# A first filter layer on 32 rows of TensorE instead of 128

## The diff under test

Two allocations get 32 partitions in place of 128. All products that read them whole (`w_f1[:, :]` with a slice of `attr`) now contract over 32 rows, and the two memsets of the set-up cover 32 partitions. Rows 21 to 31 still hold zeros in `w_f1` and ones in `attr`. Nothing else is edited.

```diff
+Z_ROWS = 32
...
-        w_f1 = sb("w_f1", [LANES, F])
+        w_f1 = sb("w_f1", [Z_ROWS, F])
...
-        attr = sb("attr", [LANES, 2, PAIR])
+        attr = sb("attr", [Z_ROWS, 2, PAIR])
```

## The program it belongs to

```python
h = relu(layernorm(x)) @ W_in2f.T
Wij = smu(edge_attr @ W_f1.T + b_f1) @ W_f2.T + b_f2   # edge_attr: 400000 x 20
x_ij = h[dst] * Wij * edge_weight[:, None]
agg = segment_sum(x_ij, src, 12500)
out = x + smu(agg @ W_o1.T + b_o1) @ W_o2.T + b_o2
```

## Baseline

| | |
|---|---|
| time, median of 3 | 4219.36 us (4214.02 to 4221.28) |
| profiled execution: time, span | 4218.67 us, 4216.9 us |
| busy: TensorE products | 3551.0 us (84%) |
| busy: TensorE weight loads | 2871.3 us (68%) |
| busy: VectorE | 3525.1 us (84%) |
| busy: GpSimd | 3057.9 us (73%) |
| busy: ScalarE | 1945.1 us (46%) |
| granted TensorE clock, mean | 0.974 of full |
| chain that ended last | GpSimd 29%, issue 24%, DMA 19%, VectorE 17%, TensorE 8% |

### Profiler output for the unedited kernel

The page is one execution under the profiler, slowest core; times in us unless marked ns, Lnnn a source line. Parts: engine busy times, 40 slices in busy tenths (PEclk is TensorE's granted clock), DMA queues, the critical chain, the costliest instruction groups (busy, mean ns, idle before and its releaser), DMA issues.

```text
span 4216.9 us, 115104 instructions
## 1 busy us (share of the span) xinstructions
PE 3551.0 (84%) x32414; PEld 2871.3 (68%) x32414; DVE 3525.1 (84%) x13469; ACT 1945.1 (46%) x5733; POOL 3057.9 (73%) x3173
## 2 busy tenths in 40 slices
PE   6777678888888888888888888888999999888988
PEld 4565456666666666766666766667777887767876
DVE  7878778888888888888887988888888998878977
ACT  4576444444444444444444444444444444433423
POOL 4777777777777777777777777777777777766733
PEclk9999989999999999999999999999999999999999
DMA  7577666777765555556565656566666767656757
GB/s 208 148 185 192 154 150 188 185 190 184 189 169 161 159 162 162 167 160 164 157 163 158 169 161 160 160 164 172 187 191 189 202 192 185 179 168 178 207 166 207
DMA packets 460267, 736.95 MB, mean 175 GB/s; under 512 B 87920, under 2 KB 256218, under 8 KB 459856
## 3 DMA queue, kind: packets, MB, share of 16 engines
q1 hardware_dynamic: 292886, 461.84, 45.4%
q0 software_dynamic: 100000, 206.60, 14.2%
q10 hardware_dynamic: 67098, 65.08, 4.8%
HBM read 465.36 MB, written 267.82 MB: 174 GB/s over the span
## 4 chain that ended last, share of the span: by engine, by line
POOL 29%; issue 24%; DMA 19%; DVE 17%; PE 8%; ACT 1%; POOLq 1%; DVEq 0%; ACTq 0%; SPq 0%
POOL sorted_rows L549 29%; DMA sorted_rows<-msg,row_idx 18%; DVE product L931 4%; PE p_seg L1166 4%; DVE msg L923 3%; DVE seg_hot L957 2%; PE p_z L1115 2%; DVE act L905 2%; DVE pick L909 1%; DVE onehot L915 1%; PE p_w L1121 1%; DVE place_max L929 1%; ACT gelu L674 1%; DMA seg<-sorted_rows 1%; DVE row_idx L942 1%
## 5 line engine op out<-in xcount | busy, mean ns | idle before, releaser
L549 POOL DMA_INDIRECT sorted_rows<-msg,row_idx x3125 | 3015.0, 965 | 1056.4 <-issue 918.2
L1121 PE MATMUL p_w<-w_f,act 128*128 128x128 f32 x6272 | 900.0, 288 | 354.5 <-ACT p_w L692 352.8
L1166 PE MATMUL p_seg<-seg_hot,seg 128*128 128x112 f32 x8288 | 1077.9, 281 | 73.0 <-DVE agg L970 60.2
L1166 PEld LDWEIGHTS p_seg<-seg_hot,seg 128*128 128x128 f32 x8288 | 1018.5, 198 | 90.0 <-issue 77.9
L1121 PEld LDWEIGHTS p_w<-w_f,act 128*128 128x128 f32 x6272 | 781.7, 196 | 396.9 <-issue 395.6
L685 ACT ACTIVATE hg<-p_h,weight 128x128 f32<-128x128 f32 x3136 | 894.7, 370 | 332.4 <-PE p_h L1132 292.3
L1115 PE MATMUL p_z<-attr,w_f 128*128 128x512 f32 x1568 | 842.5, 620 | 16.2 <-DVE act L905 11.0
L931 DVE CUSTOM_DVE_ANT_0 product<-onehot,p_pos,start_at 128x112 bf16<-128x112 bf16 x3136 | 845.7, 324 | 0.0
L678 ACT ACTIVATE msg<-node_p 128x4 f32 (+1 forms) x784 | 166.7, 213 | 1352.2 <-DMA sorted_rows<-msg,row_idx 1351.4
L1138 PEld LDWEIGHTS p_pos<-onehot,not_before 128*128 128x128 bf16 x3136 | 192.9, 97 | 744.2 <-issue 641.8
L674 ACT ACTIVATE gelu<-p_z 128x512 f32<-128x512 f32 x784 | 463.1, 591 | 445.0 <-PE p_z L1115 441.3
(11 more groups left out here) (109 smaller groups left out, 1777.7 us busy)
## 6 DMA issues: line engine op xcount, KB each, us to landing
seg<-sorted_rows SPq DMA_DIRECT2D x560, 322.5 KB
ends<-ends SPq DMA_DIRECT2D x392, 256.0 KB
seg<-sorted_rows SPq DMA_DIRECT2D x112, 516.0 KB
sorted_rows<-msg,row_idx POOLq DMA_INDIRECT x3125
sorted_rows<-zero_rows ACTq DMA_DIRECT2D x336, 129.0 KB
win<-h SPq DMA_DIRECT2D x392, 96.0 KB
attr<-in_attrT SPq DMA_DIRECT2D x392, 80.0 KB
seg<-sorted_rows SPq DMA_DIRECT2D x56, 387.0 KB
```

The source lines that it names most:

```text
L549: pool.indirect_dma_start(out=sorted_rows[:, :], out_offset=bass.IndirectOffsetOnAxis(ap=row_idx[:, slot, k:k + 1], axis=0), in_=msg[:, sl ...
L1121: last = pe.matmul(p_w[v][:, k, :], act1[:, v, k * LANES:(k + 1) * LANES], w_f2[:, :], start=False, stop=(k == TILES_U - 1), skip_group_ch ...
L1166: last = pe.matmul(out, seg[:, it.slot, l * it.tiles + k, 0:F], seg_hot[:, it.slot, l * it.tiles + k, :], start=(k == 0), stop=(k == it.ti ...
```

## Timing with the edit

The kernel needs nearly the same time, 0.41% more.

The changed kernel takes 4234.19 us (median of 10 runs, 4226.26 to 4246.73) and the kernel before, run beside it, 4216.57 us (4211.65 to 4221.51). The ratio is 1.0041, 95% interval 1.0029 to 1.0052: 17.6 us slower.

What follows compares the result with a forecast made beforehand. GpSimd's scattered stores were taken as the bound: 3125 at a pitch of 1.266 us are 3956 us of the 4217 us span. With the first layer's product unchanged, the forecast was 4220 us, range 4206 to 4250 us.

Steps and rivals of the forecast that it cites:

- likeliest case: Whole kernel: the first layer's product is as long as before and the time the same, 4220 us; within 0.2%: chance 0.65.
- The product is as long as before: First layer on TensorE: still 512 columns in two passes, 1568 products of 595 ns median, not shortened by fewer rows.
- GpSimd's pitch hides it up to 3600 us: Scattered stores, one per 1.266 us, set the pace; even 0.2 us won per unit on TensorE would not show.
- The way to the other side: TensorE's array emptied twice per unit between 32-row and 128-row products, weight loads not overlapping: 21 us, 4241 us; slower: chance 0.25.
- 71 units: Units after 3600 us, from 283 scattered stores up to 4000 us, said to run partly off GpSimd's bound.
- the chance of 0.25 for slower: Whole kernel: chance given to a slower time, beside 0.65 for within 0.2% and 0.10 for faster.
- the assumed 0.3 us: TensorE, per unit: assumed cost of emptying the array and of weight loads that no longer overlap.
- A fall of the granted clock is unlikely: Granted clock, 0.97 to 0.99 before: a fall would cost more than the emptied array, but was held unlikely.

## Afterwards

### Why the prediction was nearly right in time and wrong in its likeliest case

**The main cause.** A product of 32 rows between products of 128 rows holds up the weight loads at both of its ends. Before the change the first layer's load started 16 ns after the last product in front, and after it 203 ns. TensorE's sequence for one unit grew from 4.66 to 4.94 us, by 0.18 us in the first layer and 0.10 us in the counts behind it. This costs time only in the last 84 of 784 units, where the work runs from the bucket sum over the first layer and the Gelu to VectorE and no longer waits for GpSimd: from the 701st unit's first layer to the last one it took 499.3 us before and 520.2 us after. With 32 rows in those units alone the kernel took 4228.07 us against 4209.68 us, as much longer as with 32 rows everywhere (17.6 us). That the change of rows costs time by itself is shown by a product of one column put before an unchanged 128-row first layer in those units: with 32 rows in it the kernel took 4221.80 us, with 128 rows 4213.47 us, 8.3 us apart at clocks of 0.975 and 0.976. The change comes between 64 rows, which had the long sequence, and 65 rows, which had the short one. The Trainium skill, page "TensorEngine Tiling (Array Packing)", section Key Properties, says that changing the tiling mode drains TensorE. The late start of the load agrees with that, and the traces give the price: 0.19 us for the pair of changes around a small product, 0.28 us for the pair around the first layer.

**"The product is as long as before."** This is the step that failed. The forecast took the 595 ns per pass as untouched, since the columns are the same. The streaming did stay (587 against 592 ns at the shortest), but the product was costed alone and not with what overlaps it: the two passes take 1.05 us of the sequence in place of 0.87 us, and the first of them is recorded with 692 ns in place of 608 ns. The counts behind, which the forecast left out, take 0.10 us more.

**"GpSimd's pitch hides it up to 3600 us."** Right. The forecast held that the scattered stores, one every 1.266 us, set the pace up to there. At 3600 us both kernels were equally far, and with 32 rows in the first 700 units alone the time was 4211.27 us against 4209.68 us, no measurable loss, with TensorE 198 us busier over the run (3749.4 against 3551.0 us).

**The way to the other side**, an emptied array and weight loads that no longer overlap, was named and priced at an assumed 0.3 us per unit over 71 units, 21 us, 4241 us. That is what happened: 0.28 us in the sequence over 84 units. The 71 units were counted from the stores up to 4000 us alone; 53 more stores, 13 units, come after. The median steps grew by less than 0.28 us: the long ones from 6.24 to 6.41 us, because the counts are not on their path, and the short ones from 4.80 to 4.94 us, because VectorE had bound them before (4.66 us of TensorE in a step of 4.80 us). It should have been the likeliest case: the chance of 0.25 for slower was too small, while the range of 4206 to 4250 us held the time. That the assumed 0.3 us lay so near was luck: no row of the kernel before shows it.

**"A fall of the granted clock is unlikely."** Wrong, and its share of the loss is not isolated. The mean fell from 0.974 to 0.948, that is from 5% to 10% of the time at the lower of its two levels (1.2 against 2.4 GHz). Most of this lies in the first 1200 us (0.97 to 0.89), where GpSimd hid it. But from 3580 to 4080 us, where nothing hides it, the clock was 0.94 against 0.96, and with 32 rows in the last rounds alone 0.93. With 65 rows the sequence and the short steps of 4.80 us were those of 128 rows, and still the kernel was 5 us slower than before (ratio 1.0013, interval 1.0004 to 1.0021), at a clock of 0.960 over the run and 0.94 in the last rounds. So some 5 us of the 17.6 us may come from few rows by way of the clock there. The rest fits the median steps: 42 units at 0.17 us and 42 at 0.14 us are 13 us. This split is worked out, not isolated by a run, and one run speaks for a smaller part of the row change: 64 rows had the long sequence too and lost only 10.2 us.

### What to carry to other kernels

Fewer contraction rows saved no time here by themselves. They can hold up the weight loads at both ends of the product, so read the sequence from product to product and not the duration of one. Where a small contraction stands between 128-row products on a path that nothing hides, leave it padded to 128 rows: 65 rows kept the sequence of 128 but still lost 5 us, and 64 rows did not keep it. A cost repeated in every unit is worth only the units in which nothing slower sets the pace: count those first.

### What was not expected of the hardware

- The price falls on the neighbour too. Behind a small 32-row product the unchanged 128-row first layer took 1.05 us of the sequence, as the 32-row one does, and 0.97 us behind a small 128-row product. Its first pass carries it (697 against 676 ns), and its second is 592 ns in both.
- The granted clock of whole runs fell with fewer rows in the first layer, but not in order: medians 0.973 for 128 rows, 0.960 for 65, 0.968 for 64 and 0.949 for 32. Why it falls, and why 64 stands above 65, stays open.
- The Trainium skill, page "TensorE: Matmul & The Clock Gate", Part 3, says in one place that a weight load overlaps a product in flight only when its row group differs, and in another also when it goes to a background weight buffer. The first alone does not fit these traces: between products that all use 128 rows the load starts 0.10 us before its own product, under the one in front, and it is where the number of rows changes that it does not.
- One product more per unit between the counts in the last 84 units made the kernel faster: 0.16% with 32 rows (interval 0.07% to 0.25%), and 0.06% with 128 rows (not resolved). The clock medians were 0.979 and 0.977 against 0.976. The cause was not found.
